# One program-wide schedule for attention and feed-forward over four batches, in place of a setup phase and four batch schedules

### What does this kernel compute?

```python
xn = (x - mean(x)) / sqrt(var(x) + 1e-05)                  # x: (4, 1024, 256) f32
qkv = xn @ w_attn + b_attn                                 # (256, 768)
scores = einsum('bhqd,bhkd->bhqk', q, k) / sqrt(16)        # 16 heads, causal
attn = softmax(where(causal, scores, -1e9)) @ v
attn = attn @ w_proj + b_proj
Wg, Wu, Wd = (NVFP4_LUT[codes] * scales for each)          # (2048, 256) x2, (256, 2048)
gate, up = xn @ Wg.T, xn @ Wu.T
gelu = tanh(0.7978845608028654 * (gate + 0.044715 * gate ** 3)) * gate * 0.5 + gate * 0.5
out = x + attn + (gelu * up) @ Wd.T
```

### What does the change do?

Setup phase and main phase become one block with one list of steps for the whole program. The list merges three streams: attention (16 groups, without a break between batches), preparation (unpacking, norms, transposes, Q/K/V of the next batch, projection and store of the last one), and the feed-forward pieces of all four batches (768 and a few at the end), which are placed by a table of positions. Each feed-forward piece holds six matmuls at most, two pieces for each of gate, up and down of a pair; 40 pieces stand within the unpacking, 64 are out by the end of the first Q/K/V stage, and 96 before the first group. The order of the unpacked chunks is changed (`UNPACK`). The norm and the transpose of a unit of the next batch now stand six weight steps apart, where they were adjacent. Q/K of the next batch are computed in group 2 and V in group 3 of the batch before, and its first scores run in group 3. Smaller changes come with it: `res` becomes a ring of five units, the output of the masked maximum goes into its own PSUM bank instead of `junk` in SBUF, the early Q/K parts share the one buffer `PT`, `bv` is folded into the projection's bias, the last copies of `up` in a batch go to ScalarE like the others, and `qk_chunk` takes K of a half before Q.

```diff
-PIECES = 6 * NI + 7
-PIECES_QKV = 13
-PIECES_SCORES = 34
-PIECES_MAXIMA = 6
-PIECES_GROUPS = (30, 40, 34, 23)
-REFILL_AFTER = 96
-VECTOR_FROM = 26
...
+UNPACK = (0, 4, 8, 10, 1, 5, 2, 6, 9, 11, 3, 7)
+NC = len(UNPACK)
+CW = 512
+PIECES_UNPACK = (0, 4, 8, 10, 12, 16, 21, 26, 31, 35, 36, 40)
+PIECES_QKV = 64
+PIECES_AT = ((0, 96), (2.25, 192), (4, 276), (4.6, 296), (6.25, 384), (8, 468), (8.6, 488), (10.25, 576),
+             (16, 6 * B * NI - 8))
...
+def program_steps():
+    pieces = ffn_pieces()
     steps = []
+    issued = [0]
+    def ffn_until(count):
+        while issued[0] < min(count, len(pieces)):
+            steps.extend(pieces[issued[0]])
+            issued[0] += 1
+    def qk_steps(entries, at, b, n):
+        entries[at].append(("qk", b, n))
         for m, name in enumerate(("qk_first", "qk_rest", "qk_second", "qk_third")):
+            entries[at + 2 + 2 * m].append((name, b, n))
+    def norm_steps(entries, at, b, u, gap):
+        entries[at].append(("ln_stats", b, u))
+        entries[at + gap].append(("ln_turn", b, u))
+    steps += [*(("ln_load", 0, u) for u in range(NU)), ("codes", 0), ("ln_stats", 0, 0), ("codes", 1), ("ln_turn", 0, 0)]
+    for k in range(NC):
+        steps.append(("unpack", k))
+        if k + 2 < NC:
+            steps.append(("codes", k + 2))
+        if k == 6:
+            steps += [("fold_bias", 0), ("load_x", 0), ("load_x", NU)]
+        elif k == 8:
+            steps += [("bias", 0), ("bias", 1)]
+        ffn_until(PIECES_UNPACK[k])
+    entries = [[] for _ in range(60)]
+    entries[0] += [("ln_stats", 0, 1), ("split_attn",)]
+    entries[4].append(("ln_turn", 0, 1))
+    norm_steps(entries, 8, 0, 2, 8)
+    norm_steps(entries, 20, 0, 3, 8)
+    for n, at in enumerate((6, 14, 30, 40)):
+        qk_steps(entries, at, 0, n)
+    for j, at in enumerate((10, 12, 18, 22, 32, 34, 36, 38)):
+        entries[at].append(("v", 0, j))
+    entries[44] += [("load_x", u) for u in range(1, NU)]
+    entries[58] += [("stage", 0, 0), ("stage", 0, 1)]
+    for n, entry in enumerate(entries):
+        steps.extend(entry)
+        ffn_until(PIECES_UNPACK[-1] + (PIECES_QKV - PIECES_UNPACK[-1]) * (n + 1) // len(entries))
+    entries = [[("scores", 0, 0, h, n)] for h in range(GH) for n in range(len(CHUNKS))]
+    for j in range(2, 2 * RING):
+        entries[2 * j + 10].append(("bias", j))
+    entries += [[("maxima", 0, 0)], [], [("max_rows", 0, 0)], [], []]
+    for n, entry in enumerate(entries):
+        steps.extend(entry)
+        ffn_until(PIECES_QKV + (PIECES_AT[0][1] - PIECES_QKV) * (n + 1) // len(entries))
+    def pieces_at(x):
+        for (x0, p0), (x1, p1) in zip(PIECES_AT, PIECES_AT[1:]):
+            if x <= x1:
+                return int(p0 + (p1 - p0) * (x - x0) / (x1 - x0))
+    for G in range(B * NG):
+        b, g = G // NG, G % NG
+        entries = [[] for _ in range(2 * WSTEPS * GH)]
+        def at(e):
+            return entries[2 * e]
+        for t in range(WSTEPS):
+            for h in range(GH):
+                at(t * GH + h).append(("weights", b, g, t, h))
+        if G:
+            before = ((G - 1) // NG, (G - 1) % NG)
+            at(0).append(("mask", *before, WSTEPS - 1))
+            at(GH - 1).append(("values", *before, WSTEPS - 1))
             for n, name in enumerate(HEADS_STEPS):
+                at(GH + n).append((name, *before, 1))
         for t in range(1, WSTEPS):
+            at(t * GH).append(("mask", b, g, t - 1))
+            at(t * GH + GH - 1).append(("values", b, g, t - 1))
         for n, name in enumerate(HEADS_STEPS):
+            at(5 * GH + n).append((name, b, g, 0))
+        if G + 1 < B * NG:
+            after = ((G + 1) // NG, (G + 1) % NG)
+            first, last = (0 if G == 0 else 3), 39
+            for n in range(GH * len(CHUNKS)):
+                entries[2 * first + 1 + n * 2 * (last - first) // (GH * len(CHUNKS))].append(
+                    ("scores", *after, n // len(CHUNKS), n % len(CHUNKS)))
+            entries[2 * last + 1].append(("maxima", *after))
+            entries[2 * last + 5].append(("max_rows", *after))
+        if g == 0:
+            for n in range(4, NQ):
+                qk_steps(entries, 2 * (10 * (n - 4) + 2), b, n)
+            if b:
+                at(1).append(("v", b, 6))
+                at(5).append(("v", b, 7))
+                for u in range(NU):
+                    at(10 + 7 * u).append(("fetch", b - 1, u))
+                    at(15 + 7 * u).append(("project", b - 1, 2 * u))
+                    at(16 + 7 * u).append(("project", b - 1, 2 * u + 1))
+                    at(18 + 7 * u).append(("store", b - 1, u))
+                    if 4 * b + u + 1 < B * NU:
+                        at(22 + 7 * u).append(("load_x", 4 * b + u + 1))
+                        for j in range(2):
+                            at(25 + 7 * u).append(("bias", 2 * (4 * b + u + 1) + j))
+        if b + 1 < B:
+            if g == 1:
+                for u in range(NU):
+                    at(1 + 11 * u).append(("ln_load", b + 1, u))
+                    norm_steps(entries, 2 * (4 + 11 * u), b + 1, u, 12)
+                for u in range(3):
+                    at(22 + 11 * u).append(("refill", b + 1, u))
+            elif g == 2:
+                at(14).append(("refill", b + 1, 3))
+                for n, e in enumerate((3, 13, 23, 33)):
+                    qk_steps(entries, 2 * e, b + 1, n)
+            elif g == 3:
+                for j in range(6):
+                    at(25 + 4 * j).append(("v", b + 1, j))
+        elif g == NG - 1:
+            at(2).append(("fetch_group", 0))
+            at(4).append(("fetch_group", 1))
+            at(20).append(("fetch_group", 2))
+        if G + 2 < B * NG:
+            entries[-1].append(("stage", (G + 2) // NG, (G + 2) % NG))
+        for n, entry in enumerate(entries):
+            steps.extend(entry)
+            ffn_until(pieces_at(G + (n + 1) / len(entries)))
+    last = (B - 1, NG - 1)
+    steps += [("mask", *last, WSTEPS - 1), ("values", *last, WSTEPS - 1)]
+    ffn_until(issued[0] + 2)
+    steps += [(name, *last, 1) for name in HEADS_STEPS] + [("fetch_group", NG - 1)]
+    ffn_until(len(pieces))
+    for u in range(NU):
+        steps += [("project", B - 1, 2 * u), ("project", B - 1, 2 * u + 1), ("store", B - 1, u)]
     return steps
 
...
-        setup_phase(nc, sem, sb, banks, locals())
-        main_phase(nc, sem, sb, banks, locals(), STEPS, vring, wring)
...
-        junk = sb("junk", [P, 2, 512], bf16, own)
-        early_parts = PR[:].rearrange("p s h t -> p (s h t)").bitcast(bf16)[:, 0:4 * 3 * 512].rearrange(
-            "p (n c t) -> p n c t", n=4, c=3)
-        OP = QS[:, 0].rearrange("p h t -> p (h t)").bitcast(f32).rearrange("p (k t) -> p k t", k=KT)
+        OP = sb("OP", [P, KT, UNIT], f32)
+        OP_last = QS[:, 0].rearrange("p h t -> p (h t)").bitcast(f32).rearrange("p (k t) -> p k t", k=KT)
+        unpack_bank = (banks[3], banks[6], banks[7])
...
         @block.sync
...
+                elif s[0] == "ln_load":
+                    b, u = s[1:]
+                    wait(sp, part3, b * NQ)
+                    if b and u >= 2:
+                        sp.wait_ge(v_full, vring[("ln_turn", b, u - 2)] + 1)
+                    sp.dma_start(tokens_of(b, u), x_in[b, u * UNIT:(u + 1) * UNIT, :].rearrange(
+                        "(t p) h -> p t h", p=P)).then_inc(ln_loaded[u], 16)
+                elif s[0] == "ln_turn" and s[1]:
+                    b, u = s[1:]
+                    sp.wait_ge(v_free, vring[s] + 1)
+                    sp.dma_start(xn_dram[b, u], PX[:].bitcast(f32).rearrange("p s (k t) -> p s k t", k=KT)).then_inc(xs_stored, 16)
...
+                elif s[0] == "stage":
+                    b, g = s[1:]
+                    m, first = g // 2, (g % 2) * GH
+                    sp.wait_ge(spilled, (b * NQ + 4 * (m + 1)) * SPILL)
+                    if b * NG + g >= 2:
+                        before = ((b * NG + g - 2) // NG, (b * NG + g - 2) % NG)
+                        sp.wait_ge(w_full, wring[("weights", *before, WSTEPS - 1, GH - 1)] + 1)
+                    for h in (0, 2):
+                        for which, dst in ((1, KS), (0, QS)):
+                            src = qk_dram[b, m, which].rearrange("c (r h) t -> (c r) h t", h=8)
+                            sp.dma_start(dst[0:KS_ROWS, g % 2, h:h + 2],
+                                         src[:, first + h:first + h + 2]).then_inc(staged[g % 2][h // 2], 16)
...
+                elif s[0] == "fetch":
+                    b, u = s[1:]
+                    wait(sp, o_stored, 32 * NG * (b + 1))
+                    if u:
+                        sp.wait_ge(v_full, vring[("project", b, 2 * u - 1)] + 1)
+                    elif b:
+                        sp.wait_ge(v_full, vring[("project", b - 1, TT - 1)] + 1)
+                    for g in range(NG):
+                        half = slice((g % 2) * GH * HD, (g % 2 + 1) * GH * HD)
```

(139 more changed lines are left out.)

1187 lines of the change are left out of this document (532 added, 655 removed).

### What does the profiler show before the change?

One profiled execution on the slowest core, in us unless ns is written; L12 is line 12 of the kernel. 1 busy time (PEld: TensorE's weight loads), 2 busy tenths in 40 slices (PEclk: granted clock), 3 DMA queues, 4 the chain that ended last, 5 costly groups with the idle time before them and its releaser, 6 DMA issues.

```text
span 1380.5 us, 22610 instructions
## 1 busy us (share of the span) xinstructions
PE 1183.2 (86%) x8368; PEld 863.1 (63%) x8368; DVE 877.7 (64%) x2285; ACT 727.7 (53%) x1494; POOL 507.7 (37%) x470
## 2 busy tenths in 40 slices
PE   1358997888997998888998899788899899899998
PEld 0347765655666865555667875565566786566666
DVE  5866775757534877575734777575753587575733
ACT  1324465555753355464773456555575346666673
POOL 1434533232433543323243453323244253424333
PEclk9569999989999999899999999999999999999999
DMA  5116023221115302312012701312111611302011
GB/s 120 38 35 187 2 77 99 72 62 40 47 36 165 83 32 77 93 59 80 25 39 83 193 19 60 108 62 77 39 35 41 189 52 50 98 17 55 9 40 46
DMA packets 74253, 94.59 MB, mean 69 GB/s; under 512 B 12960, under 2 KB 60576, under 8 KB 74144
## 3 DMA queue, kind: packets, MB, share of 16 engines
q1 hardware_dynamic: 63648, 82.67, 20.2%
q10 hardware_dynamic: 10496, 10.49, 2.5%
HBM read 48.70 MB, written 44.04 MB: 67 GB/s over the span
## 4 chain that ended last, share of the span: by engine, by line
PE 56%; DVE 18%; DMA 9%; ACT 4%; issue 3%; POOL 3%; SPq 2%; ACTq 0%; POOLq 0%; DVEq 0%
PE bank L862 16%; PE bank L937 10%; PE bank L897 9%; PE bank L970 8%; PE bank L923 8%; DMA QS<-qk_parts 5%; DVE junk L780 4%; DVE MX L778 3%; PE bank L882 3%; DVE A L825 2%; ACT PR L675 2%; DVE QF L743 1%; PE bank L913 1%; DVE QF L737 1%; POOL PR L620 1%
## 5 line engine op out<-in xcount | busy, mean ns | idle before, releaser
L675 ACT ACTIVATE PR<-bank 128x512 f32<-128x512 f32 (+3 forms) x768 | 357.1, 493 | 296.1 <-PE bank L923 290.6
L780 DVE CUSTOM_DVE_ANT_0 junk<-bank,causal 128x128 bf16<-128x128 f32 (+3 forms) x512 | 242.8, 483 | 100.2 <-PE bank L897 95.1
L639 POOL TENSOR_TENSOR A<-A,U 128x512 f32<-128x512 f32 x128 | 164.1, 1282 | 362.7 <-DVE A L836 362.7
L897 PE MATMUL bank<-KS,QS 96*128 96x512 bf16 (+3 forms) x768 | 243.8, 340 | 42.6 <-DMA QS<-qk_parts 24.4
L970 PE MATMUL bank<-WD,HI 128*128 128x256 f32 x1024 | 255.3, 316 | 16.8 <-POOL LO L643 16.8
L862 PE MATMUL bank<-xT,WG 128*128 128x256 f32 x1536 | 252.4, 305 | 0.0
L923 PE MATMUL bank<-QS,KS 99*128 99x512 bf16 (+3 forms) x768 | 245.4, 340 | 8.0 <-ACT PR L675 4.6
L862 PE MATMUL bank<-xT,WU 128*128 128x256 f32 x1536 | 248.1, 300 | 0.0
L862 PEld LDWEIGHTS bank<-xT,WG 128*128 128x128 f32 x1536 | 213.0, 196 | 29.0 <-issue 22.7
L778 DVE TENSOR_REDUCE MX<-bank 128x1 f32<-128x512 f32 x256 | 176.2, 688 | 71.5 <-PE bank L897 70.2
L862 PEld LDWEIGHTS bank<-xT,WU 128*128 128x128 f32 x1536 | 208.1, 192 | 20.6 <-issue 10.4
(11 more groups left out here) (94 smaller groups left out, 1138.9 us busy)
## 6 DMA issues: line engine op xcount, KB each, us to landing
KS<-qk_parts SPq DMA_DIRECT2D x32, 384.0 KB, 6.4
QS<-qk_parts SPq DMA_DIRECT2D x32, 384.0 KB, 7.2
head_outputs<-OD SPq DMA_DIRECT2D x32, 256.0 KB, 2.0
qk_parts<-PR SPq DMA_DIRECT2D x16, 384.0 KB, 2.6
qk_parts<-PX SPq DMA_DIRECT2D x16, 384.0 KB, 2.6
xn_parts<-PX SPq DMA_DIRECT2D x12, 512.0 KB, 2.6
xT<-xn_parts ACTq DMA_DIRECT2D x12, 512.0 KB, 3.7
qk_parts<-PR SPq DMA_DIRECT2D x16, 256.0 KB, 3.0
```

What stands on the lines that cost most here:

```text
L639: nc.gpsimd.tensor_tensor(A[:, i % 2, :], A[:, i % 2, :], U[:], ALU.mult).then_inc(product, 1)
L675: nc.scalar.activation(PR[:, t % 2, h, 0:512 - off], wbank[use % 2][:, 0:512 - off], ACT.Exp, scale=0.25).then_inc(w_free, 1)
L780: nc.vector.tensor_tensor_reduce(out=junk[:, use % 2, 0:w], in0=bank[:, 0:w], in1=causal[:, 512 - w:], scale=1.0, scalar=LOWEST, op0=ALU.a ...
L897: last = nc.tensor.matmul(dst[:, 0:k1 - k0], QS[0:KS_ROWS, g % 2, h, qb * P:(qb + 1) * P], KS[0:KS_ROWS, g % 2, h, k0:k1], start=True, sto ...
```

### How fast was the old version?

| | before |
|---|---|
| median of three runs | 1380.05 us (1379.62 to 1386.03) |
| profiled execution | 1382.44 us, span 1380.5 us |
| mean granted TensorE clock | 0.947 |
| TensorE busy | 1183.2 us (86%) |
| VectorE busy | 877.7 us (64%) |
| ScalarE busy | 727.7 us (53%) |
| GpSimd busy | 507.7 us (37%) |
| chain that ended last | PE 56%, DVE 18%, DMA 9% |

### What did the forecast say?

TensorE was taken to bound the kernel, busy 1183.2 of 1380.5 us, with its idle time and granted clock. 1380 - 28 - 50 - 5, with 5 given back, made 1302; 1297 us predicted for some clock loss returning, range 1260 to 1335.

### What happened to the run time?

The kernel now needs 2.9% less time.

The changed kernel takes 1340.59 us (median of four runs, 1338.68 to 1344.69) against 1379.84 us (1378.63 to 1386.03). The ratio is 0.971, with a 95% interval of 0.9682 to 0.9738: 39 us faster, where 83 us were forecast, and outside the range given. The changed kernel was not timed again beside them, so a difference between an experiment and the changed kernel is good to a few us.

A forecast was written before the change was run, and what follows sets the result against it.

The forecast's parts named there:

- the three seams between batches: Seams: waits there other than those for the norms and for QS from the DMA, 5 us taken off.
- The wait for the norms: Seams and groups: next batch's transposes behind VectorE's norm chain, 49.9 us in 12 times; the whole 50 us taken off.
- The opening: Unpacking, 0 to 89.5 us: length kept, 40 feed-forward pieces put into it, net 28 us of gain.
- The strongest way to slower: Masked maximum writing full f32 output into PSUM: if doubled, VectorE at 1120 us binds groups with scores, time about 1420 us.
- everything behind the opening: Seams and groups: 50 us off for the norms' wait, 5 for other seam waits, 5 given back to clock or in-order waits.
- The waits for the staged Q and K: Seams and groups: TensorE's waits for QS from the DMA, 24.4 us, have no new slack and stay.
- The clock loss of the opening: Unpacking, granted clock 0.58 in its last 67.5 us: part may come back, so 1297 us was said instead of 1302.

### Why the gain was 39 us and not 83

**The main cause of the gain**, as far as a run shows it, is that the first scores of a batch are no longer a stage of their own between batches. With the scores, maxima and rows of maxima of each batch's first group put back between the batches, and 0.7 of that group's feed-forward pieces with them, the kernel took 1372.46 us instead of 1340.59: 32 us, beside a net gain of 39. A middle batch of some 2070 TensorE instructions took 323.6 us before, takes 302.9 us now, and took 310.4 us with the stage put back. The prediction gave the three seams between batches 5 us in all: that term was too small. TensorE's idle time in the old stages was indeed short, 9 us in the three together. What the term left out is what the work of that stage does elsewhere. Spread over the last group, the 48 scores fill TensorE while ScalarE makes exponentials, and the weight steps that go on while the next rows of maxima are prepared hide that chain: with the stage put back TensorE waited 11.7 us for exponentials and 12.3 us for the rows of maxima, against 2.8 and 3.4 us without it. The stage put back was emptier than the old one (18 us idle against 9), so the 32 us are an upper bound; less these 9 us an estimate for the old stages is 23 us.

**The wait for the norms did not vanish: this step of the prediction failed.** It took the 49.9 us that TensorE's transposes waited for the norms of the next batch off the time, because norm and transpose now stand six weight steps apart. With that distance alone put into the kernel before, the wait fell to 5.5 us and the time did not fall (ratio 1.0035, 1.0014 to 1.0055). What grew was the wait of the score matmuls for the row maxima that VectorE takes from their banks, from 8.5 to 39.6 us. With the distance taken out of the changed kernel the time rose by 12 us, not 50. The reason is in the changed kernel's own timeline. VectorE's chain of norm is one block of dependent operations, and the maxima that free the two score banks stand behind it. Here is TensorE at such a block (L918 is a weight step, L885 a score, MX the maxima):

```profile
580.92 0.34 PE L918 MATMUL bank<-QS,KS 99*128 99x384 bf16 x1
586.72 0.61 PE L885 MATMUL bank<-KS,QS 96*128 96x512 bf16 x1 [5.46 <-DVE MX L736]
```

VectorE in the same time, the first and the last two operations of the norm and the first maximum behind it:

```profile
581.21 0.75 DVE L684 BATCH_NORM_STATS2 stats<-QF 128x6 f32<-128x256 f32 x2 [1.76 <-DMA QF<-in_L_attn_encodings]
...
584.45 0.16 DVE L238 SCALAR_TENSOR_TENSOR rs<-rs 128x2 f32<-128x2 f32 x1
584.65 0.73 DVE L691 TENSOR_SCALAR QF<-QF,mv,rs 128x256 f32<-128x256 f32 x2
...
586.07 0.54 DVE L736 CUSTOM_DVE_ANT_0 bank<-bank,causal 128x384 f32<-128x384 f32 x1
```

From 581.21 to 585.38 the chain holds VectorE for 4.2 us, and 1.8 us more before it, as its load has not landed. TensorE fills two banks with scores and stops. In the old schedule it made no gain whether it stopped at a transpose or at a score; in the changed one the place was worth 12 us. With nine of the chain's small operations left out in twelve norms (those tokens are then scaled by a rough root), 1.8 us each, the kernel took 1311.24 us, 29 us less. So the length of the chain on VectorE is the larger price, and the place of the transposes the smaller one. The Trainium skill states in "PSUM — Partial Sum Buffer", section "Engine vs sequencer instructions", that the queues of ScalarE, VectorE and GpSimd are strict FIFO; the trace agrees, as the maxima stay behind the norm although their banks are full. On the length of such a chain, "VectorE: DVE Perf Modes" of the Trainium skill, section on the TRN2 errata, gives a fixed term of about 150 cycles, measured on a large copy, for one VectorE operation; an estimate from it is 156 ns at 0.96 GHz. The nine operations on 128x2 numbers take 0.16 us each in the trace, so the trace agrees that they are nearly all fixed cost.

**The opening was forecast as 28 us of gain and was 19 us of loss: the second step that failed, and the one that put the time outside the range.** The prediction kept the length of the unpacking, since VectorE's part of it did not grow, and counted 40 pieces of 0.70 us as free. The last unpacking transposes came at 107.0 us instead of 87.8. With the pieces taken out of the unpacking, and nothing else changed but their later places, they came at 70.6 us, and the kernel took 1320.14 us, 20 us less. So the pieces cost the unpacking 36 us for 28 us of TensorE's work. No engine was full: TensorE was busy 47.9 of those 107 us and VectorE 65.2. That the pieces are the cause is measured; how they cost it is argued from the trace: the cost lies in the one order that each engine keeps. A chunk goes VectorE, GpSimd, TensorE, ScalarE, VectorE, and a pair of the feed-forward layer goes TensorE, ScalarE, VectorE, ScalarE, VectorE, GpSimd, ScalarE, GpSimd, TensorE; each link of one chain stands behind links of the other that are still waiting. One such case, from the chain that ended last in the changed kernel:

```profile
83.92 0.17 POOL QS L530
84.08 2.03 issue
86.11 1.85 POOL res L544 x2
87.95 1.23 POOL LO L561
```

TensorE waits 12.1 us for this LO (the low part of a pair). Its input was ready at 79.9 us and GpSimd was idle from 79.3 to 83.9 us, but the scaling of a chunk (L530) stands first in GpSimd's order, and VectorE had that chunk's codes ready only at 83.8 us. Then come the scaling, two biases (L544) and LO. Once TensorE also waited 10.7 us for the tile through which a bias is folded, a step that only the changed kernel has. The deferral of three norms behind the unpacking was about neutral: with the old opening whole, norms early and pieces out, the time was 1323.84 us, 17 us less than the whole change and 4 us more than with the pieces alone taken out.

**What was right, and what was luck.** TensorE with its waits bounds the kernel, before and after. The strongest way to slower that the prediction named, a masked maximum that doubles as its output goes to PSUM, did not come: 494 ns against 483. For everything behind the opening 50 us of gain were forecast (55, less 5 given back) and 62 us were measured. That nearness is luck, as 50 of the 55 us stood for the norms' wait, whose time did not go, and the largest part that the runs show, up to 32 us, came from the seams. The waits for the staged Q and K (QS, by DMA) were to stay at 24.4 us and are 17.3 us; from the first group on they fell from 21.5 to 9.5 us, a gain that the prediction put at nothing. The clock loss of the opening did not come back. The granted clock over the unpacking is 0.81 where it was 0.69, but up to the first scores it is 0.81 over 169.6 us against 0.74 over 119.0 us, an estimated 64 and 62 us at the lower of its two levels.

**The clock makes a wait dearer than its length.** After the stop of 5.46 us shown above, the granted clock is 0.50 from 586.7 to 590 us, 0.76 to 592 us, and full from there on; before the stop it was 1.00. In the run with the shorter norm the waits for MX fell by 15 us and the time by 29. From the first weight step on TensorE idled 18.7 us less, and its busy time for the same work was 8.8 us shorter, at mean grants of 0.960 against 0.951, an estimated 26 us less at 1.2 GHz. The Trainium skill, "TensorE: Matmul & The Clock Gate", section "Terms", puts the penalty of throttled time at that time multiplied by one minus the ratio of the clocks; for 26 us at half rate that is an estimate of 13 us. The trace shows 8.8 us of busy time, which is less, and the measurement decides. Part of the time at the lower level falls into the waits themselves: the grant was already down to a mean of 0.78 within the stop shown, from 580.9 to 586.7 us.

**The sum, by the runs:** 1380, and 17 for the opening, minus 12 for the norms' distance and minus 32 for the seam, is 1353 us; some 12 us less were measured. Parts taken out one at a time need not add up: the norms' distance, 12 us here, was worth nothing in the old schedule. Before each of the three old stages of scores stood another one, for Q/K/V of the next batch, of some 46 us with TensorE idle for 6 to 9 us of it, 22 us in all. The change merged it too, and it was not tried alone; nor were the even spread of the pieces over the groups, the ring of `res` and the V products in group 3. So who earned these 12 us stays open.

### What carries over to other kernels?

A wait of TensorE names the instruction that stood at the front, not the work that has to shrink: before moving a consumer away from a slow block of an in-order engine, look at what else stands behind the block, and how many buffers cover it (here two banks, against a block of 4.2 us). Shorten or split the block first. Work put between the links of a latency-bound chain is not free because the engine is idle; count how often each engine's order makes one chain wait for the other, and try it with the pieces taken out. A stage between batches whose main engine looks over 90% busy can still be worth merging, for what it can hide.

### What was not expected of the hardware?

Putting 40 short pieces into a stage in which TensorE was busy 24.6 us of 70.6 lengthened the stage by 36 us. And 21 us of VectorE's time taken out in twelve blocks gave 29 us, more than the time itself: TensorE idled 18.7 us less, and its busy time fell by 8.8 us, as it had the lower clock for less of it.
